# Two transformer layers on one core: feed-forward and output products in three passes of halves, score products joined in pairs, turned tiles in pairs, new orders

### Which function is being tuned?

```python
x = layernorm(x + softmax_attention(x))        # 16 heads of 128
x = layernorm(x + ffn(x))                      # (x @ weight) * scale, then shrunk by tanh of its norm
x = layernorm(x + lightning_attention(x))      # 16 heads of 16, chunks of 128
x = layernorm(x + experts(x))                  # 8 experts of 176, top 2, and a shared one of 704

# lightning_attention: step over the chunks (4 per batch), kv starts at zero
inter = einsum('bhcd,bhde->bhce', qi * q_decay, kv)
scores = einsum('bhcd,bhsd->bhcs', qi, ki) * dmask
intra = einsum('bhcs,bhse->bhce', scores, vi)
kv_new = r_C * kv + einsum('bhcd,bhce->bhde', ki * k_decay, vi)
out = inter + intra
# then
attn = attn * rsqrt(mean(attn ** 2) + 1e-5) * rms_w
return attn @ Wo
```

### Which lines change?

The feed-forward weights and `wo` are split into halves once, and their activations in each batch, and both products become three fp32r passes. The parity mask moves from the keys to the queries, so that one product of a strip serves both heads with 256 columns. The first tile of each batch, where the state is zero, leaves out the product with the state. The transposes of the probabilities are issued two tiles to a `yield`. Buffers and semaphores follow, and every string of `ORDERS` is new.

```diff
 ORDERS = {
     "tensor": dict(
-        first=("JJJTTJTTSSSSAJJJJOSSOTTTTSSJASJSOOTTTSTSJAJJOSSOTTTTSSJAJJOOTTTTSSSSJAJJOSSOTTTTSSJAJJOOTTTTSSSS"
...
+        first=("JJJTJTSSSSJAJJSSSTOSTOJTASSJJSOTSOJAJTTOOSSSSAJJTJSSJSOTSOJAJTTOOSSSSAJJTJSSJSOTSOJAJTTOOSSSSAJJ"
...
+    ffn_low = carve.take(KC, D)
...
-    ffn_w = m.sb("ffn_w", [P, KC, D])
-    wo = m.sb("wo", [P, BLOCKS, D])
+    ffn_w = [m.sb("ffn_w_hi", [P, KC, D], F32R)[:], ffn_low]
+    wo_whole = m.sb("wo", [P, 2, BLOCKS, D], F32R)
+    wo = [wo_whole[:, x] for x in range(2)]
...
-    decay = m.sb("decay", [P, STRIPS, PARITIES, BLOCKS * P])
+    decay = m.sb("decay", [P, STRIPS, BLOCKS, PARITIES, P])
...
-    x1t = masked[:, 0:KC]
+    x1t = x2t
...
-    qt, kt = m.sb("qt", [P, BLOCKS * P]), m.sb("kt", [P, PARITIES, BLOCKS * P])
-    qt_decayed = kt[:, 0]
-    attn_t = qt
-    attn_t_squares = kt[:, 1]
+
+    qt, kt = m.sb("qt", [P, BLOCKS, PARITIES, P]), m.sb("kt", [P, BLOCKS * P])
+    qt_decayed = m.sb("qt_decayed", [P, BLOCKS, P])
+    warm = qt[:, 0].rearrange("p a b -> p (a b)")
+    attn_t_whole = m.sb("attn_t", [P, 2, BLOCKS * P], F32R)
+    attn_t = [attn_t_whole[:, x] for x in range(2)]
+    attn_t_squares = qt[:, 1].rearrange("p a b -> p (a b)")
...
@@ tensor
         def turns(b):
             for hd in range(H0 * b, H0 * (b + 1)):
-                for t in range(T):
-                    turn(hd, t)
+                for half in range(2):
+                    turn(hd, 2 * half)
+                    turn(hd, 2 * half + 1)
                     yield
...
-        HALVES = [(g, p) for p in range(PARITIES) for g in range(BLOCKS)]
+        HALVES = [(g, p) for g in range(BLOCKS) for p in range(PARITIES)]
...
-                    for c in range(KC):
-                        last = pe.matmul(target[:, t * D:(t + 1) * D], x1t[:, c, row:row + P], ffn_w[:, c],
-                                         start=(c == 0), stop=(c == KC - 1))
+                    for n, (p, c) in enumerate(SPLIT_PASSES):
+                        last = pe.matmul(target[:, t * D:(t + 1) * D], x1t[p[0]][:, c, row:row + P],
+                                         ffn_w[p[1]][:, c], start=(n == 0), stop=(n == 3 * KC - 1))
...
-                for n, (g, p) in enumerate(HALVES):
+                for g in range(BLOCKS):
                     for j in range(STRIPS):
                         rows = slice(j * STRIP, (j + 1) * STRIP)
-                        last = pe.matmul(target[j][:, n * P:(n + 1) * P], kt[rows, p, g * P:(g + 1) * P],
-                                         qt[rows, g * P:(g + 1) * P], start=True, stop=True)
-                        if n == len(HALVES) - 1:
+                        last = pe.matmul(target[j][:, g * PARITIES * P:(g + 1) * PARITIES * P],
+                                         kt[rows, g * P:(g + 1) * P],
+                                         qt[rows, g].rearrange("q a n -> q (a n)"), start=True, stop=True)
+                        if g == BLOCKS - 1:
                             mark_ready(last, "scores", b, t, j)
...
-                pe.wait_ge(state_ready, T * b + t + 1)
-                pe.wait_ge(decayed, T * b + t + 1)
-                for g in range(BLOCKS):
-                    last = pe.matmul(mixed[:, g * P:(g + 1) * P], state[:, g], qt_decayed[:, g * P:(g + 1) * P],
-                                     start=False, stop=True, skip_group_check=True)
...
+                if t > 0:
+                    pe.wait_ge(state_ready, T * b + t + 1)
+                    pe.wait_ge(decayed, (T - 1) * b + t)
+                    for g in range(BLOCKS):
+                        last = pe.matmul(mixed[:, g * P:(g + 1) * P], state[:, g], qt_decayed[:, g],
+                                         start=False, stop=True, skip_group_check=True)
...
-                pe.wait_ge(attn_t_done, T * b + t + 1)
+                wait_taken(pe, "mixed", b, t)
                 target = take(pe, "rows", b, t)
                 for g in range(BLOCKS):
-                    pe.matmul(target[:, 0:D], attn_t[:, g * P:(g + 1) * P], wo[:, g],
+                    pe.matmul(target[:, D:D + 1], attn_t_squares[:, g * P:(g + 1) * P], ones[:],
                               start=(g == 0), stop=(g == BLOCKS - 1))
-                wait_taken(pe, "mixed", b, t)
-                for g in range(BLOCKS):
-                    last = pe.matmul(target[:, D:D + 1], attn_t_squares[:, g * P:(g + 1) * P], ones[:],
-                                     start=(g == 0), stop=(g == BLOCKS - 1))
+                for n, (p, g) in enumerate(SPLIT_PASSES):
+                    last = pe.matmul(target[:, 0:D], attn_t[p[0]][:, g * P:(g + 1) * P], wo[p[1]][:, g],
+                                     start=(n == 0), stop=(n == 3 * BLOCKS - 1))
...
@@ scalar
-                mark_taken(act.activation(x1t[:, c], target[:], ACT.Copy), "x1t", b, c)
+                act.activation(x1t[HI][:, c], target[:], ACT.Copy).then_inc(x1t_high, 1)
...
-                mark_taken(act.activation(qt[:], target[:, 0:BLOCKS * P], ACT.Copy), "qt", b, t)
+                for p in range(PARITIES):
+                    last = act.activation(qt[:, :, p], target, ACT.Copy, scale=parity[:, p:p + 1])
+                mark_taken(last, "qt", b, t)
...
-                for p in range(PARITIES):
-                    last = act.activation(kt[:, p], target[:, 0:BLOCKS * P], ACT.Copy, scale=parity[:, p:p + 1])
-                mark_taken(last, "kt", b, t)
+                mark_taken(act.activation(kt[:], target[:, 0:BLOCKS * P], ACT.Copy), "kt", b, t)
...
-                act.activation(attn_t[:], mixed, ACT.Copy).then_inc(attn_t_done, 1)
-                yield
-                mark_taken(act.activation(attn_t_squares, mixed, ACT.Square), "mixed", b, t)
+                act.activation(attn_t[HI], mixed, ACT.Copy).then_inc(attn_t_done, 1)
+                yield
+                act.activation(attn_t_squares, mixed, ACT.Square).then_inc(attn_t_done, 1)
...
@@ vector
+            for c in range(KC):
+                dve.wait_ge(x1t_high, KC * b + c + 1)
+                mark_taken(dve.tensor_tensor(x1t[LO][:, c], bank_used("x1t", b, c)[:],
+                                             x1t[HI][:, c].bitcast(F32), ALU.subtract), "x1t", b, c)
+                yield
...
+                def attn_t_low():
+                    dve.wait_ge(attn_t_done, 2 * (T * b + t + 1))
+                    mixed = bank_used("mixed", b, t)[:, 0:BLOCKS * P]
+                    mark_taken(dve.tensor_tensor(attn_t[LO], mixed, attn_t[HI].bitcast(F32), ALU.subtract),
+                               "mixed", b, t)
...
@@ gpsimd
-                wait_ready(pool, "scores", b, t, STRIPS - 1)
-                pool.tensor_tensor(qt_decayed, qt[:], q_decay[:], ALU.mult).then_inc(decayed, 1)
+                if t > 0:
+                    wait_taken(pool, "qt", b, t)
+                    link(pool.tensor_tensor(qt_decayed[:], qt[:, :, 0], qt[:, :, 1], ALU.add))
+                    pool.tensor_tensor(qt_decayed[:], qt_decayed[:], q_decay[:].rearrange("q (g n) -> q g n", g=BLOCKS),
+                                       ALU.mult).then_inc(decayed, 1)
```

More of the change, by code:

```diff
@@ L136 @@
     "tensor": dict(
-        first=("JJJTTJTTSSSSAJJJJOSSOTTTTSSJASJSOOTTTSTSJAJJOSSOTTTTSSJAJJOOTTTTSSSSJAJJOSSOTTTTSSJAJJOOTTTTSSSS"
[L138 to L147, removed]
+        first=("JJJTJTSSSSJAJJSSSTOSTOJTASSJJSOTSOJAJTTOOSSSSAJJTJSSJSOTSOJAJTTOOSSSSAJJTJSSJSOTSOJAJTTOOSSSSAJJ"
+               "TJSSJSOTSOJAJTTOOSSSSAJJTJSSJSOTSOJAJTTOOSSSSAJJTJSSJSOTSOJAJTTOOSSSSAJJTJSSJSOTSOJAJTOTSSSSAO"),
+        middle=("JJTJSSJOTOSSJJATJSSXOXSSTOXAXJTJJSSOTOSSAJJTOTOSSSSAJJTJJSXSOXTOSSXAJJXTXOSSSSTOJXAJXTJSSJOTOSSX"
+               "AXJJXTXSSSSTOOJAXJTOOXJSSJTXSSAJJXTXSSSSTOOXAJJXTJSSXJOTOSXSAJXJTTOOSSSSAJXXJTXJSSJOTXOSSAXJJTJS"
+               "SOXSSTOXAJTJJSSOTXOSSAJJTOTSSSSAO"),
+        last=("JJTJJSSOTOSSJAJJSSSTOXSXTOJAXXTJSSJOTOSSAJJTTSSSSAOOJJXTXJSOSJTXOSSAXJXJTTOOSSXSSAXJJXTOXJSSJXTO"
+               "SSXAXJJXTOSSSSTXOAJJXTXJSSXJOTOSSXAXJJXTOSSSSTXOAJJXTXJSSXJOTOSSXAXJJXTOSSSSTXOAJJTXJSSJOTOSSJAJ"
+               "TTOSSSSAXOXJJTXJSXSJOXTOSSTATXXOAOOO"),
+        experts_first="EEEEXXEEXXEEEEEEEEYYEEEEEXXEEXXEEEXEEXEEXXXXXEXEXEEXXXXXEEXEXEEXXXXXEEYXEYYXEEEEYYEEXEX",
+        experts_middle="EEEEEEEEEEEEEEEEEEEEXXEEEXEXEXEEEEEEEEEEEEEEXEEEXEEEEEEE",
         experts_last="EEEEEEEEEEEEEEEEEEEEEEEEEEEEEEEEEEEEEEEEEEEEEEEEE",
@@ L150 @@
     "scalar": dict(
[L151 to L160, removed]
+        first=("JJTTWTJTXJWWWWJSSWXASJXJSXTWTWSSTTJSSATTJSSJTTWWWWJSSAJTTTTWWSSSASJJTTJJSSTTWWWWJSSAJTTTTWWSSSAS"
+               "JJTTJJSSTTWWWWJSSAJTTTTWWSSSASJJTTJJSSTTWWWWJSSAJTTTTWWSSSASJJTTJJSSTTWWWWJSSAJTTTTWWSSSASJJTTJJ"
+               "SSTTWWWWJSSAJTTTTSSSASJJTTJJJSTTSJSSAJTTTTSSASS"),
+        middle=("JJTTJJSSTTJJAXXXXSSTTXJXSSTTXSASXXXXJTTXJJXTTSSSASJJTTTTSASXJXSJXSXTTJJXXTTSSXSSAJJXTTXXXSSTTJSS"
+               "AJXTTXJJSSTTSASXJJXTTXXSSTTJSSAXXJTTJJTTSSXXSASJJTTXSTTSXXSASJJXTTJXXSJSTTASJSXXJTTTTSSASSJXJTTX"
```

(94 more changed lines are left out.)

20 lines of the change are left out of this document (11 added, 9 removed).

### What did one profiled run look like?

One profiled execution on the slowest core, in us unless ns is written; L12 is line 12 of the kernel. 1 busy time (PEld: TensorE's weight loads), 2 busy tenths in 40 slices (PEclk: granted clock), 3 DMA queues, 4 the chain that ended last, 5 costly groups with the idle time before them and its releaser, 6 DMA issues. The chain is left out here.

```text
span 2289.1 us, 45177 instructions
## 1 busy us (share of the span) xinstructions
PE 2242.3 (98%) x15736; PEld 2013.3 (88%) x15736; DVE 1677.6 (73%) x4334; ACT 1204.1 (53%) x2983; POOL 935.6 (41%) x1261
## 2 busy tenths in 40 slices
PE   9999999999999999999999999999799999999998
PEld 7998998999899899989988998899677888888887
DVE  7888778778787877878777778777756665656654
ACT  6666655655665665566556655755533223232222
POOL 6553433433443343334334343443254433433343
PEclk9999999999999999999999999999999999999999
DMA  7443223222322322232223223222300000000000
GB/s 245 144 160 111 83 75 120 84 84 75 112 93 75 111 86 87 78 111 79 88 84 119 67 85 124 83 81 76 98 9 10 19 19 19 1 19 19 19 10 10
DMA packets 65088, 176.03 MB, mean 77 GB/s; under 512 B 6880, under 2 KB 25952, under 8 KB 64736
## 3 DMA queue, kind: packets, MB, share of 16 engines
q1 hardware_dynamic: 64864, 173.14, 23.1%
...
## 5 line engine op out<-in xcount | busy, mean ns | idle before, releaser
L819 ACT ACTIVATE fused_arena<-fused_bank 128x512 fp32r<-128x512 f32 (+3 forms) x1024 | 507.4, 518 | 366.4 <-PE fused_bank L529 125.6
L1122 DVE TENSOR_TENSOR fused_arena<-fused_bank,fused_arena 128x512 fp32r<-128x512 f32 (+3 forms) x896 | 494.2, 571 | 139.9 <-ACT fused_arena L819 133.4
L1538 POOL TENSOR_SCALAR fused_probs<-fused_probs,fused_exp_inverse 128x128 f32<-128x128 f32 (+3 forms) x512 | 283.9, 567 | 268.4 <-DVE fused_exp_inverse L1176 263.2
L502 PE MATMUL fused_bank<-fused_arena 128*128 128x512 f32 x1536 | 388.0, 395 | 4.3 <-DVE fused_arena L1137 3.7
L865 ACT ACTIVATE fused_probs<-fused_probs,fused_lowest 128x128 f32<-128x128 f32 (+3 forms) x512 | 285.2, 559 | 145.1 <-DVE fused_lowest L1170 143.9
L502 PEld LDWEIGHTS fused_bank<-fused_arena 128*128 128x128 f32 x1536 | 281.7, 188 | 65.7 <-DVE fused_arena L1137 6.2
L519 PE MATMUL fused_bank<-fused_arena 128*128 128x128 f32 (+3 forms) x1536 | 303.9, 331 | 3.4 <-DVE fused_arena L1122 2.3
L1160 DVE TENSOR_SCALAR fused_probs<-fused_bank 128x128 f32<-128x128 f32 (+3 forms) x512 | 242.0, 485 | 80.0 <-PE fused_bank L519 69.4
L540 PEld LDWEIGHTS fused_bank<-fused_arena 128*128 128x128 f32 x1536 | 245.7, 188 | 30.9 <-DVE fused_arena L1122 8.1
L1531 POOL TENSOR_TENSOR fused_bias<-fused_distance,fused_slope 128x512 f32<-128x512 f32 x128 | 134.5, 1051 | 328.2 <-DVE fused_lowest L1170 328.2
L540 PE MATMUL fused_bank<-fused_arena 128*128 128x512 f32 (+3 forms) x1536 | 261.4, 319 | 3.7 <-DVE fused_arena L1122 3.6
...
## 6 DMA issues: line engine op xcount, KB each, us to landing
...
```

The costliest lines, as they stand in the source:

```text
L502: last = pe.matmul(target[:], weight[:, p[0], at:at + DH], xt[p[1]][:, c], start=(n == 0), stop=(n == 3 * KC - 1))
L819: act.activation(dst, src, ACT.Copy, scale=scale).then_inc(unit_high, 1)
L1122: last = dve.tensor_tensor(dst, src, high_part, ALU.subtract)
L1538: pool.tensor_scalar(p, p, exp_inverse[:, c:c + 1], 1.0, ALU.mult, ALU.mult).then_inc(probs_ready, 1)
```

### How fast was the old version?

| what | us |
|---|---|
| median of 3 runs | 2291.01 |
| profiled execution: its own time | 2290.88 |
| profiled execution: span | 2289.1 |
| TensorE (PE) busy | 2242.3 (98%) |
| VectorE (DVE) busy | 1677.6 (73%) |
| ScalarE (ACT) busy | 1204.1 (53%) |
| GpSimd (POOL) busy | 935.6 (41%) |
| PE, score products L687 | 37.5, 1024 instructions |
| PE, output product L722 | 32.9, 128 instructions |
| PE, feed-forward product L656 | 29.3, 128 instructions |
| PE, state product L705 | 22.8, 128 instructions |
| PE, turned probabilities L529 | 188.8, 1280 instructions |
| PE, longest total wait: L755 for the low half of the hidden rows | 8.7 in 10 waits |

### What was expected?

TensorE was taken to bound the kernel, busy 2242.3 of 2289.1 us. Terms of 6.1, 4.5, 4.4 and 2.5 us sum to 17.5, with perhaps 1 or 2 more: 2272 us forecast, a 0.8% gain, range 2260 to 2284.

### What happened to the run time?

Run time stayed within half a per cent, down by 0.31%.

The changed kernel takes 2284.13 us (median of 9 runs, 2281.07 to 2285.59) against 2291.0 us. The ratio is 0.9969, with a 95% interval of 0.9960 to 0.9978: 0.3% faster, where 0.8% had been forecast, and 0.13 us outside the range.

The account below looks back on a forecast made before the run.

Parts of the forecast that it names:

- time taken off TensorE comes out nearly whole: Whole kernel: TensorE busy 2242.3 of 2289.1 us, so its savings shorten the kernel, provided the new orders add no waits.
- the sum of the prediction: Savings on feed-forward, output and state products and scores: 6.1, 4.5, 4.4 and 2.5 us, together 17.5 us.
- the two products in three passes: Feed-forward and output products as three fp32r passes instead of f32: 6.1 and 4.5 us saved.
- the feed-forward product: Eight products per batch at 0.36 us instead of 0.455: 0.76 us less a batch, 6.1 us over eight batches.
- the output product: Each of 32 tiles: six passes in 0.72 us instead of four instructions in 0.86, 4.5 us saved.
- The state product: First tile of each batch leaves out this product, which took 0.55 us: 4.4 us saved.
- The scores: Over 32 tiles, half as many instructions, twice as wide; only overhead of the 37.5 us can shrink: 2.5 us saved.
- the four terms: Feed-forward product, output product, state product and scores on TensorE, priced together at 17.5 us saved.
- fewer changes between kinds of products: Turned tiles in pairs on TensorE: no transpose removed, but perhaps 1 or 2 us more saved.
- way to the other side: Longer output-product chain and new orders: TensorE waits 0.8 us in each of 32 tiles, 26 us, ending at 2298 us.

### Why was the prediction wrong?

The main cause: the new order of the first batch costs 9.2 us, most of the 12.1 us between the forecast 2272 and the measured 2284.13. With only that batch's strings put back (and its turned tiles one to a step again), the kernel takes 2274.95 us, a ratio to the kernel before of 0.9935 (0.9921 to 0.9948) instead of 0.9969 (0.9960 to 0.9978). That this is only 3 us from the forecast is in part luck: the products gave 12.3 of the 17.5 us that they were priced at, and the new strings of the middle batches made up for it.

The prediction held that time taken off TensorE comes out nearly whole. It does where the batches run steadily: in the six middle batches TensorE is busy for 13.5 us less, and they got 15.5 us shorter. These are 2.6 us each where the sum of the prediction gave 2.2, but by the kernel before with the new strings only 1.7 of them are the code's and 0.9 are the strings'.

It priced the two products in three passes at 10.6 us together. Making them in plain f32 again cost the changed kernel 9.0 us (2293.12 us), 1.16 us in each middle batch. The direction and the mechanism were right, both sizes were too large. The price for one f32 feed-forward product, 0.455 us, came from one stretch of 3.64 us for sixteen instructions, whose first 0.75 us ran at half clock. The steady price is lower: an f32 product of 256 columns is two instructions of 0.216 us, 0.43 us, against 0.36 for three passes. Over all batches, from start to start, the feed-forward product went from 27.6 to 23.1 us, 4.5 us where 6.1 had been forecast. For the output product the 0.86 us of before was right, but its six passes take 0.79 us and not 0.72: it went from 27.7 to 25.3 us, 2.4 us where 4.5 had been forecast. These 6.9 us are less than the 9.0 that the run shows; where the rest lies is open. The Trainium skill says in FP8 and Floating Point Precision, section TensorE Precision Notes, that true FP32 takes four passes through the array. The trace agrees in size, with 0.43 us for one such product against 0.12 us for a pass of the same width, a ratio of 3.6.

The state product left out in one tile of four was priced at 4.4 us and went from 15.9 to 11.4, as forecast. The scores were priced at 2.5 us and gave 0.9 (35.5 to 34.6): half the instructions stream the same columns, and a tile's group takes 1.15 us instead of 1.17. So the four terms gave 12.3 us by start to start where the sum had 17.5.

The sum gave the new orders no cost, and 1 or 2 us of gain for fewer changes between kinds of products. This is the step that failed most. The new strings on the old code made it 4.0 us slower (2295.0 us): 0.9 us won in each middle batch, 3.5 us lost in the first batch, 4.6 in the last heads with the layers beside them. In the changed kernel the first batch lost 7.6 us in the trace, for the same 1157 matrix instructions, and the last heads with their layers won only 1.7 us.

The prediction's way to the other side, a slower kernel, had the mechanism of a new wait, but put it in the 32 tiles of the linear attention, 0.8 us each. There it did not show: the middle batches have about 1 us of recorded idle time on TensorE each, no more than before. The waits came where nothing of the arithmetic had changed. In the first batch VectorE, ScalarE and GpSimd also prepare weights, and TensorE has little other work ready. It waited 2.2 us at 30.4 us and 2.8 us at 40.9 us, and behind each wait its clock was halved, to 1.2 GHz, for 3.4 us: at that level twelve products took 3.47 us instead of 2.02. Two halvings cost 1.7 us each, so by this estimate 3.4 of the 7.6 us are clock and 3.1 us are more idle time (7.2 us between products in that batch against 4.1); 1.1 us are not placed. The Trainium skill, TensorE: Matmul & The Clock Gate, section What's actually happening, has it that the throttled clock is the default state and activity releases it. The trace agrees, with a granted clock of 0.50 from 33.30 to 36.70 and from 43.60 to 47.00 us, each right behind a wait, and 1.00 in between.

None of the single steps that were tried makes those waits. They stood, at 2.1 and 1.5 us, in the old code with the new strings, which has no weight splits. With the decay table in one load instead of eight the first batch stayed at 194.1 us. With VectorE's set-up step moved behind the step that TensorE waited for, that wait fell from 2.2 to 0.6 us, others for scaled probabilities grew from 3.1 to 6.4 us, and the time stayed the same, 2283.59 us. Only the old strings as a whole took them away: with them no trace has a stretch at half clock in the first batch, and it takes 186.9 to 189.1 us, against 190.3 to 196.8 us in every trace with the new ones. What makes the new ones short of ready work, letter by letter, was not settled, nor why the batch lost 7.6 us in the changed kernel and 3.5 on the old code. What the new strings of the last heads cost in the changed kernel was not measured either: the loss of 4.6 us was seen on the old code alone, though TensorE is idle 2.7 us longer there in the changed kernel than before. Of the 9.2 us between the medians with the first batch's old and new strings, the two traces show 5.4 in that batch; where the other 3.8 lie is open. One load instead of eight gave 3.5 us with the new strings (2280.67 us, not clear of the changed kernel's runs) and nothing in the time with the old ones (2276.18 against 2274.95 us), so a small cost of the loads is neither shown nor excluded.
